# Experts' blocks: which row a place without a token reads

**Profile.** How to read it: one execution, slowest core, us unless ns; L and a number is a source line. 1 busy time by engine, 2 the same in 40 slices (tenths; PEclk the granted TensorE clock), 3 DMA queues, 4 the chain that set the end, 5 groups by cost and what they waited for, 6 DMA issues and landing times. The chain is left out here.

```text
span 1737.2 us, 35172 instructions
## 1 busy us (share of the span) xinstructions
PE 1555.8 (90%) x11991; PEld 1275.7 (73%) x11991; DVE 1288.5 (74%) x3669; ACT 931.6 (54%) x1732; POOL 888.5 (51%) x770
## 2 busy tenths in 40 slices
PE   5899999999999999787976999999999999874984
PEld 5778888888888888686853677777777776652863
DVE  3188888888888888446566888888888888648545
ACT  2355555555555555323224777677777776612542
POOL 2256655444555551001057776677776775003756
PEclk8999999999999999998988999999999999976997
DMA  4542222333223220351020010000100015053585
GB/s 149 189 115 77 73 72 73 95 86 87 78 72 81 73 72 21 134 181 31 1 80 18 21 38 20 21 20 21 38 20 21 21 38 184 2 196 143 165 140 151
DMA packets 92721, 135.37 MB, mean 78 GB/s; under 512 B 13488, under 2 KB 73424, under 8 KB 91952
## 3 DMA queue, kind: packets, MB, share of 16 engines
q1 hardware_dynamic: 82704, 114.02, 21.6%
q0 software_dynamic: 4368, 11.41, 3.5%
q10 hardware_dynamic: 5520, 8.26, 1.3%
HBM read 107.91 MB, written 33.48 MB: 81 GB/s over the span
## 5 line engine op out<-in xcount | busy, mean ns | idle before, releaser
L528 ACT CAST a_pT_hi<-a_t 125x512 fp32r<-125x512 f32 x336 | 175.3, 595 | 275.7 <-PE a_t L477 275.7
L1439 PEld LDWEIGHTS a_t<-ident,a_probs 112*125 112x125 f32 x1536 | 204.8, 187 | 77.1 <-issue 44.9
L576 DVE CUSTOM_DVE_ANT_0 a_probs<-a_s,cx_mask_add 128x500 f32<-128x500 f32 x336 | 216.4, 673 | 46.8 <-issue 46.7
L1439 PE MATMUL a_t<-ident,a_probs 112*125 112x112 f32 x1536 | 239.9, 282 | 8.4 <-ACT a_pT L1543 5.7
L1638 DVE TENSOR_SCALAR_CACHE_REDUCE a_probs<-a_s 112x500 f32<-112x500 f32 (+1 forms) x384 | 234.6, 667 | 4.7 <-PE a_s L1416 3.4
L589 DVE TENSOR_TENSOR a_pT_lo<-a_t,a_pT_hi 125x512 fp32r<-125x512 f32 x336 | 210.7, 682 | 10.7 <-ACT a_pT_hi L528 10.5
L1551 ACT ACTIVATE a_probs<-a_probs,a_row_min 112x1484 f32<-112x1484 f32 x128 | 197.4, 1542 | 0.0
L1543 ACT COPY a_pT<-a_t 125x448 f32<-125x448 f32 x192 | 102.0, 531 | 160.1 <-PE a_t L1439 160.1
L550 ACT ACTIVATE a_probs<-a_probs,a_row_min 128x1500 f32<-128x1500 f32 x112 | 175.5, 1567 | 18.2 <-DVE a_row_min L581 18.2
L42 POOL TENSOR_TENSOR cx_cT_hi<-cx_rawT,cx_ones 128x1500 fp32r<-128x1500 f32 x16 | 43.0, 2687 | 277.9 <-DMA cx_raw<-in_ctx 277.9
L477 PEld LDWEIGHTS a_t<-ident,a_probs 128*125 128x125 f32 x1344 | 163.3, 187 | 12.3 <-ACT a_probs L550 4.2
(11 more groups left out here) (391 smaller groups left out, 3716.2 us busy)
## 6 DMA issues: line engine op xcount, KB each, us to landing
ew_routed<-in_expert_w SPq DMA_DIRECT2D x4, 3072.0 KB, 23.2
cx_rawT<-in_ctxT SPq DMA_DIRECT2D x16, 750.0 KB
cx_raw<-in_ctx SPq DMA_DIRECT2D x16, 750.0 KB
a_rawT<-in_ctxT SPq DMA_DIRECT2D x16, 750.0 KB, 4.1
y_d<-in_expert_w SPq DMA_DIRECT2D x1, 7552.0 KB, 26.2
y_d<-mx_y SPq DMA_DIRECT2D x59, 128.0 KB, 3.0
cx_q_raw<-q_d SPq DMA_DIRECT2D x16, 448.0 KB, 14.6
c_raw<-o_d SPq DMA_DIRECT2D x4, 1792.0 KB, 9.0
```

The lines of the kernel that those rows point to most:

```text
L528: act.copy(pT_hi[unit][:, 4 * f:4 * f + 4, r * RT:(r + 1) * RT], t_ps[f][0:KT, :].rearrange("p (k t) -> p k t", t=RT)).then_inc(turn_hi, 1)
L576: ins = dve.tensor_tensor_reduce(probs[s % 2][:, keys], s_ps[c][:, 0:CK], cx.mask_add[p][:, keys], -SCALE, BIG, ALU.add, ALU.min, part_min ...
L1439: mm = pe.transpose(bank[0:KT, r * TT:(r + 1) * TT], probs[u % 2][:, r, j * KT:(j + 1) * KT], ident[0:TT, 0:TT])
```

**Starting point.**

| | before |
|---|---|
| time, median of 3 | 1738.64 us (1735.7 to 1741.48) |
| the profiled execution's own time | 1738.96 us |
| its span in the profile | 1737.2 us |
| mean granted TensorE clock | 0.957 |
| busy: TensorE, VectorE, ScalarE, GpSimd | 90%, 74%, 54%, 51% |
| row gathers (L1960), issued 1601.4 to 1675.1 us | 59, to landing 2.7 / 3.8 / 13.1 us (min / median / max) |
| those of them from 1615 to 1640 us | 20, to landing 3.1 / 3.5 / 4.0 us |
| stores `y_d<-mx_y`, 128 KB each | 59, median to landing 3.0 us |
| gathers of results (L1973) | 32, the first at 1689.3, the last at 1728.5 us; those into `mx_xnT`, eight, from 1699.3 to 1708.0 us, one in 1.24 us |
| DMA share and rate, 1645 to 1665 us | 0.72, 167 GB/s |
| DMA share and rate, 1665 to 1685 us | 1.01, 115 GB/s |

**Computes.**

```python
x = x + jnp.tanh(g_ffn[1]) * _L1_ffn_ref(_layernorm(x, axis=-1), ...)

def _L1_ffn_ref(hidden, router_w, expert_bias, gate_w, up_w, down_w, shared_gate_w, ...):
    # flat: 896 x 256, E = 32 experts, K = 4, inner width 128
    scores = jnp.sqrt(jax.nn.softplus(flat @ router_w.T))
    _, idx = jax.lax.top_k(scores + expert_bias, K)
    topv = jnp.take_along_axis(scores, idx, axis=1)
    topv = topv / (topv.sum(axis=-1, keepdims=True) + 1e-20)
    probs = zeros((T, E)).at[arange(T)[:, None], idx].set(topv)
    for each expert e:
        out += probs[:, e:e + 1] * _clamped_swiglu(flat, gate_w[e], up_w[e], down_w[e])
    return out + _clamped_swiglu(flat, shared_gate_w, shared_up_w, shared_down_w)
```

**Modification.** The constant table `plan` gets one more column, with 1, 8, 15, ... 890 in partitions 0 to 127. Two VectorE operations put that number into `found` wherever it is 0, so that an empty place in partition p gathers row 7 p instead of row 0.

```diff
-PLAN = {"before": TT, ..., "ahead": 1, "full": 7}
+PLAN = {"before": TT, ..., "ahead": 1, "full": 7, "spare": 1}
...
-        yg1, found = sc.sb("yg1", [128, NTILE * D]), sc.sb("found", [128, NBLK])
+        yg1, found, spare = sc.sb("yg1", [128, NTILE * D]), sc.sb("found", [128, NBLK]), sc.sb("spare", [128, NBLK])
...
             ch.link(dve.tensor_reduce(found[:, :], rows[:, :, :].rearrange("p n b -> p b n"), AX.X, ALU.add))
+            ch.link(dve.scalar_tensor_tensor(spare[:, :], found[:, :], 0.0, plan[:, plan_columns("spare")].broadcast_to([128, NBLK]),
+                                             ALU.is_equal, ALU.mult))
+            ch.link(dve.tensor_tensor(found[:, :], found[:, :], spare[:, :], ALU.add))
             ch.link(dve.tensor_scalar(found[:, :], found[:, :], 1.0, float(NT), ALU.max, ALU.min))
             dve.tensor_scalar(row_of[:, :], found[:, :], 1.0, None, ALU.subtract).then_inc(rows_kept, 1)
...
+    plan[:, plan_columns("spare")] = np.arange(1, NT, NT // SLOT)[:SLOT, None]
```

More of the change, by code:

```diff
@@ L1801 @@
 NPICK = NTILE * TOPK
-PLAN = {"before": TT, "experts_before": NTILE * E, "experts_to": E, "place": SLOT, "block": NBLK, "base": NTILE, "ahead": 1, "full": 7}
+PLAN = {"before": TT, "experts_before": NTILE * E, "experts_to": E, "place": SLOT, "block": NBLK, "base": NTILE, "ahead": 1, "full": 7, "spare": 1}
 ROUND = 12582912.0
```

**Effect.** The kernel needs nearly the same time, 0.47% less.

The kernel took 1732.03 us, the median of 7 runs (1727.42 to 1733.31), against 1738.88 us before, the median of 7 runs on the same chip (1735.7 to 1741.48). The ratio, which is estimated from the runs and is not the quotient of the two medians (0.9961), is 0.9953, with a 95% interval of 0.9941 to 0.9965: faster by 0.5%, with 6.85 us between the medians. The profiled execution took 1733.19 us, its span is 1731.4 us, and its mean granted clock 0.962.

The account below looks back on a forecast made before the run. The prediction took GpSimd's wait for stores, then its 32 almost gapless gathers of results, to set the end. 1738.6 - 9.5 (shorter wait) + 0.45 (added operations) = 1729.5 us, range 1724 to 1735 us 8 times in 10.

Parts of the forecast that it names:

- The cause: Last gathers of rows: slow landing, 8.2 to 13.1 us, is reads of one row in each other's way; back to 3 to 4 us.
- The prediction's opening: Gathers filling the experts' blocks: 3,584 picks for 7,552 places, so over half are without a token and each reads row 0.
- The way to slower that the prediction feared: Gathers of rows: scattered reads dearer, partly filled blocks landing in about 10 us, 1760 us; slower by over 0.3%: 0.04.
- The link to the end: Slow gathers delay stores sharing the DMA engines; ScalarE waits 12.6 us, TensorE 5.5, GpSimd 12.5 before its gathers of results.
- One term: GpSimd's 12.5 us wait before gathers of results: the store needed lands 8 to 11 us sooner, put at 9.5 us.
- The added operations: Two small VectorE operations ahead of the first gather: 0.20 us each, about 0.45 us more with their gaps.
- The sum: Whole kernel: 1738.6 - 9.5 + 0.45 = 1729.5 us; faster by over 0.3%: 0.84, within 0.3%: 0.12.

**Why the prediction was right, and where its sum was off.**

**The cause was right.** The prediction took the slow gathers at the end of the experts' stage to be many reads of one row of 1 KB in each other's way. With every instruction of the changed kernel kept and only the row numbers set back to row 0, it took 1739.42 us, as much as before (ratio 1.0001, 0.9991 to 1.0012). With row 448 for all of them it took 1739.54 us; with two rows, distant or side by side, 1729.35 to 1731.45 us. So the main cause of the 6.85 us is that 15 gathers in a row, those of the wholly empty blocks, no longer read one single row 128 times each. The prediction's opening also counted the empty places of the partly filled blocks; they have no share that shows, as with only the 15 last blocks spread the kernel took 1729.12 us. The way to slower that the prediction feared, that scattered rows are dearer to read than one repeated row, shows nowhere: after the change the longest landing of all 59 gathers is 4.3 us.

**The link to the end was right.** The slow reads filled the DMA engines (88.4% of their time from 1664 to 1680 us for the gathers alone, and 13.3% for the stores), and a store of the results took up to 14.14 us. This agrees with the Trainium skill, "DMA: Bandwidth & Descriptors", section "Issuing engines are not separate DMA queues": transfers end up on the same 16 DMA engines whichever engine issues them, and interleave. The late gathers themselves did not stall TensorE, as 18 buffers lie ahead of it; the late stores stalled ScalarE for 12.6 us, TensorE for 5.5 us, and GpSimd for 12.5 us ahead of the gathers of results, from which everything to the end is paced. After the change no wait of ScalarE for a store is left.

**One term was drawn wrongly.** The prediction gave back 9.5 of GpSimd's 12.5 us and left one wait of 3 us, ahead of the first eight gathers of results. The trace has 8.9 us back and 3.6 us left, but elsewhere. Ahead of the first eight only 1.2 us remain, and a second wait of 2.4 us, which the prediction did not have, stands ahead of the next eight. For this input the first eight wait until block 35 is stored and the other three eights until block 43 is, which ScalarE copies out at 1676.7 and at 1689.7 us in the profile after, and GpSimd, with 11.3 us less of the first wait, now comes to the second before block 43 is ready. The gathers of results, line L1973 before and L1974 after, first the kernel before, show it:

```profile
L1973 POOL DMA_INDIRECT mx_xn<-y_d,mx_place_of x8: 922/926/953, 1689.3 to 1697.9; - x8
L1973 POOL DMA_INDIRECT mx_xnT<-y_d,mx_place_of x8: 918/928/1008, 1699.3 to 1708.0; - x8
```

```profile
L1974 POOL DMA_INDIRECT mx_xn<-y_d,mx_place_of x8: 922/928/952, 1680.6 to 1689.2; - x8
L1974 POOL DMA_INDIRECT mx_xnT<-y_d,mx_place_of x8: 923/924/932, 1693.3 to 1701.9; - x8
```

From the last start of one eight to the first of the next it is 1.4 us before and 4.1 us after. TensorE could not have been sooner at its pace: the chain lists its matmuls back to back up to 1689.44 us, and then the copy and the store (2.29 us) that GpSimd waits for.

**The added operations** were put at 0.45 us. They take 0.23 us each, 0.50 us with gaps, and the kernel that has them but reads row 0 is not measurably slower than before.

**The sum.** Forecast were 1729.5 us and 9.4 us less than before; measured 1732.03 us and 6.85 us less, with an interval of the ratio that stands for 6.1 to 10.3 us. The four kernels with two rows or with the last blocks alone came out at 7.6 to 10.3 us below before. Apart from the two added operations, what the change does lies between the first gather of rows and the last gather of results (the first start in the first line of each pair, and the last start in the second; before, then after):

```profile
L1960 POOL DMA_INDIRECT mx_xg<-xn_d,mx_row_of x35: 942/946/1675, 1601.4 to 1675.1; - x35
L1973 POOL DMA_INDIRECT mx_yg<-y_d,mx_place_of x16: 921/927/1059, 1709.4 to 1728.5; - x16
```

```profile
L1961 POOL DMA_INDIRECT mx_xg<-xn_d,mx_row_of x35: 942/946/1682, 1604.0 to 1677.7; - x35
L1974 POOL DMA_INDIRECT mx_yg<-y_d,mx_place_of x16: 918/927/1220, 1703.3 to 1722.7; - x16
```

That is 127.1 us before and 118.7 us after, 8.4 us less. With all empty places on one row, row 0 or row 448, it is 127.7 and 126.9 us; with two rows, or only the last blocks spread, 117.9 to 118.2 us. So the term that was put at 9.5 us measures 8.2 to 9.8 us, whichever two profiles are compared, and its size was nearly right.

The rest of the difference lies ahead of the gathers. In the chain the experts' stage begins at 1542.60 us in the profile before and at 1547.58 us in the one after, and at 1542.73 us with row 0 for all empty places, though the instructions are those of the kernel after. Before, after, and after with row 0, in this order:

```profile
1542.60 2.72 DVE mx_ln_stats L93 x8
```

```profile
1547.58 2.72 DVE mx_ln_stats L93 x8
```

```profile
1542.73 2.72 DVE mx_ln_stats L93 x8
```

From there to the first gather of rows it is 58.8 us before and 56.4 us after, at a granted TensorE clock of 0.63 and 0.72; with row 0 it is 57.3 us at 0.69. The longer stretch goes with the lower clock; whether the change has a part in these 2.4 us stays open, as there is one profile of the kernel before. The spans, 1737.2 and 1731.4 us, differ by 5.8 us: 8.4 and 2.4 us less, and 5.0 us more from the late start. Among the kernels that spread the empty places, the two profiles with a late start have spans of 1730.9 and 1731.4 us and the three others 1726.1 to 1727.1 us. A late start is therefore a likely part of the 2.5 us by which the forecast missed; how often the runs without a profile had one is not known, and the runs of the kernel after lie 5.9 us apart.

**What to carry to other kernels.**

Where a gather has places that nobody needs, give them several source rows and not one common default: two rows were already enough here, and the added column and operations cost too little to measure (1739.42 us against 1739.08 us, with an interval of the ratio of 0.9991 to 1.0012). Look for it in the DMA view of a stretch: here the share of the engines rose to 1.01 while the rate fell to 115 GB/s, against 0.72 and 167 GB/s just before. It took a run of such gathers: with row 0 left only in the empty places of the blocks that hold tokens, no gather took more than 3.8 us. The victim need not be the gather that is slow, but may be another transfer on the same DMA engines, and what it gives back is limited by the next resource in line, here TensorE's pace, which left a wait of 2.4 us.

**What the runs showed of the hardware that was not expected.**

One row of 1 KB, read 128 times by each of the gathers that come every 1.25 us, gave the gathers 1.11 MB in 16 us, 69 GB/s, at 0.52 to 0.56 us of a DMA engine for each packet; two rows, also two adjacent ones, gave 0.15 to 0.17 us and kept up with the 105 GB/s that were asked for. Two adjacent rows are as good as two distant ones (1729.35 and 1731.45 us), which speaks against a larger piece of memory, one that holds both rows, being busy. What in the memory path serves one row so slowly isn't shown by these runs, nor how slow the gathers must come for one row to be enough.

The start of the last stage also moved by 5.5 us between the eight profiles, of kernels whose instructions are alike up to it. It lies at 1542.1 to 1543.8 us in five of them, and at 1547.0 to 1547.6 us in three: the kernel after, the one with row 448 alone and the one with two alternating rows, so with one row and with several. Some 3 us of it are there by 880 us of the span, where the load of `a_rawT` from the input is first issued (876.2 to 877.2 us against 879.7 to 880.0 us). The cause is open.
